# Routed units of two sizes, 9 of 256 rows and 15 of 512, in a two-layer mixture-of-experts kernel

## The edit

A layer now has 24 routed units in place of 23: nine slots of 256 rows first, then fifteen of 512, together 9,984 rows in place of 11,776. An expert's last unit is small when 256 rows or fewer are left for it. Small slots that no such unit fills take the halves of whole units beyond the fifteenth, or padding. The operations of a small unit work on 256 columns; its weights are loaded and split in full. The unit tables are computed for both sizes, with a second set of tables and a choice between them. The loops over units are written out on all engines. The padding behind each expert's rows is 256 rows in place of 512.

```diff
-ROUTED_UNITS = (TOP * TOKENS + EXPERTS * (UNIT - 1)) // UNIT
+HALF = UNIT // 2
+HALVES = (TOP * TOKENS + EXPERTS * (HALF - 1)) // HALF
+HALF_UNITS = EXPERTS + 1
+FULL_UNITS = (HALVES - HALF_UNITS) // 2
+ROUTED_UNITS = FULL_UNITS + HALF_UNITS
 UNITS = BLOCKS + ROUTED_UNITS
+
+
+def slots():
+
+    left = [("half", n) for n in (6, 5, 4, 3, 2, 1, 0, 7, 8)]
+    left += [("full", FULL_UNITS - 1 - n) for n in range(FULL_UNITS)]
+    return left
+
+
+SLOTS = slots()
+SLOT_TILES = [UNIT // P if kind == "full" else HALF // P for kind, _ in SLOTS]
+
+
+def tiles_of(u):
+    return UNIT // P if u < BLOCKS else SLOT_TILES[u - BLOCKS]
+
+
+def cols_of(u):
+    return tiles_of(u) * P
+
+
+def tiles_sent(v):
+    return 16 * sum(SLOT_TILES[v % 2:v:2])
+
+
...
 PAD_UNIT = EXPERTS * REGION
 ROW = D + 2
-PAD_SETS = 4
+PAD_SETS = 6
...
+        count_of, units_of, end_of, base_of, over, passed, moved, step_of = (
+            r[n] for n in ("count_of", "units_of", "end_of", "base_of", "over", "passed", "moved", "step_of"))
+        expert_f, row_f, row_left, expert_left, next_row = (
+            r[n] for n in ("expert_f", "row_f", "row_left", "expert_left", "next_row"))
+        steps = const[:, C_STEP:C_STEP + 2 * EXPERTS]
         region = const[:, C_REGION:C_REGION + EXPERTS]
...
+        index = const[:, C_INDEX:C_INDEX + 2 * ROUTED_UNITS].rearrange("p (l u) -> p l u", l=2)
+        offset = const[:, C_OFFSET:C_OFFSET + 2 * ROUTED_UNITS].rearrange("p (l u) -> p l u", l=2)
         chain.then(dve.tensor_tensor(count_of[:, :], next_row[:, :], region, ALU.subtract))
...
+        chain.then(dve.tensor_tensor(over[:, :, :, :].rearrange("p e l k -> p e (l k)"),
+                                     count_of[:, :].unsqueeze(2).to_broadcast([P, EXPERTS, 2 * EXPERTS]),
+                                     steps.unsqueeze(1).to_broadcast([P, EXPERTS, 2 * EXPERTS]), ALU.is_gt))
+        for l in range(2):
+            last = dve.tensor_reduce(units_of[:, l, :], over[:, :, l, :], AX.X, ALU.add)
+        chain.then(last)
+        chain.then(dve.tensor_tensor(units_of[:, 1, :], units_of[:, 1, :], units_of[:, 0, :], ALU.subtract))
+        for l in range(2):
+            last = dve.tensor_tensor_scan(end_of[:, l, :], self.t["ones"][:, 0:EXPERTS], units_of[:, l, :], 0.0,
+                                          ALU.mult, ALU.add)
+        chain.then(last)
+        dve.scalar_tensor_tensor(out=base_of[:, 1, :], in0=units_of[:, 0, :], scalar=float(UNIT), in1=region,
+                                 op0=ALU.mult, op1=ALU.add)
+        chain.then(dve.tensor_tensor(base_of[:, 0, :], end_of[:, 0, :], units_of[:, 0, :], ALU.subtract))
+        chain.then(dve.scalar_tensor_tensor(out=base_of[:, 0, :], in0=base_of[:, 0, :], scalar=-float(UNIT), in1=region,
                                             op0=ALU.mult, op1=ALU.add))
 
...
+        for l in range(2):
+            dve.tensor_tensor(passed[:, l, :, :], end_of[:, l, :].unsqueeze(1).to_broadcast([P, ROUTED_UNITS, EXPERTS]),
+                              index[:, l, :].unsqueeze(2).to_broadcast([P, ROUTED_UNITS, EXPERTS]), ALU.is_le)
+        chain.then(dve.tensor_tensor(step_of[:, :, :], base_of[:, :, 1:], base_of[:, :, 0:EXPERTS - 1], ALU.subtract))
+        for l in range(2):
+            dve.tensor_reduce(expert_f[:, l, :], passed[:, l, :, 0:EXPERTS - 1], AX.X, ALU.add)
+            last = dve.tensor_tensor(moved[:, l, :, :], passed[:, l, :, 0:EXPERTS - 1],
+                                     step_of[:, l, :].unsqueeze(1).to_broadcast([P, ROUTED_UNITS, EXPERTS - 1]),
+                                     ALU.mult)
+        chain.then(last)
+        for l in range(2):
+            last = dve.tensor_reduce(row_f[:, l, :], moved[:, l, :, :], AX.X, ALU.add)
+        chain.then(last)
+
+        dve.tensor_tensor(expert_left[:, :], expert_f[:, 1, :], expert_f[:, 0, :], ALU.subtract)
+        chain.then(dve.tensor_tensor(row_f[:, :, :], row_f[:, :, :], offset, ALU.add))
+        dve.tensor_tensor(expert_left[:, :], expert_left[:, :], passed[:, 0, :, EXPERTS - 1], ALU.mult)
+        chain.then(dve.tensor_scalar(row_f[:, 1, :], row_f[:, 1, :], base_of[:, 1, 0:1], None, ALU.add))
+        dve.tensor_tensor(r["expert_of"][:, :], expert_f[:, 0, :], expert_left[:, :], ALU.add)
+        chain.then(dve.tensor_tensor(row_left[:, :], const[:, C_PADROW:C_PADROW + ROUTED_UNITS], row_f[:, 1, :],
                                      ALU.subtract))
...
+        chain.then(dve.tensor_tensor(row_left[:, :], row_left[:, :], passed[:, 1, :, EXPERTS - 1], ALU.mult))
+        chain.then(dve.tensor_tensor(row_f[:, 1, :], row_f[:, 1, :], row_left[:, :], ALU.add))
+        chain.then(dve.tensor_tensor(row_left[:, :], row_f[:, 1, :], row_f[:, 0, :], ALU.subtract))
+        dve.tensor_tensor(expert_left[:, :], passed[:, 0, :, EXPERTS - 1], passed[:, 1, :, EXPERTS - 1], ALU.mult)
+        chain.then(dve.tensor_tensor(row_left[:, :], row_left[:, :], passed[:, 0, :, EXPERTS - 1], ALU.mult))
+        dve.tensor_scalar(r["wait_of"][:, :], expert_left[:, :], -1.0, 2.0 * self.f + 2.0, ALU.mult, ALU.add)
+        dve.tensor_tensor(r["row_of"][:, :], row_f[:, 0, :], row_left[:, :], ALU.add)
         dve.tensor_copy(r["fill_row"][:, :], next_row[:, :]).then_inc(self.s["units_ready"], 1)
 
 
...
+def run_steps(step):
+
+    for u in range(UNITS + 2):
         step(u, u)
...
-            sp.dma_start(c["unit_rows"][p][:, :, :], scattered[bass.ds(first, UNIT), :]
+            sp.dma_start(c["unit_rows"][p][:, 0:SLOT_TILES[u], :], scattered[bass.ds(first, SLOT_TILES[u] * P), :]
...
-        with sp.Fori(1, ROUTED_UNITS // 2) as pair:
-            for p in range(2):
-                load(pair * 2 + p, p)
-        for u in range(ROUTED_UNITS // 2 * 2, ROUTED_UNITS):
+        for u in range(2, ROUTED_UNITS):
             load(u, u % 2)
...
-        fill = e % 2 * UNIT
-        eng.dma_start(self.scattered[bass.ds(first, UNIT), :].rearrange("(p j) c -> p j c", p=P),
-                      self.t["a"]["padding"][fill:fill + UNIT, :].rearrange("(p j) c -> p j c", p=P)
+        fill = e * HALF
+        eng.dma_start(self.scattered[bass.ds(first, HALF), :].rearrange("(p j) c -> p j c", p=P),
+                      self.t["a"]["padding"][fill:fill + HALF, :].rearrange("(p j) c -> p j c", p=P)
...
-            for j in range(UT):
+            pool.tensor_tensor(turn[:, u + 1:u + 2], turn[:, 0:1], turn[:, 0:1], ALU.add)
+            for j in range(SLOT_TILES[u]):
...
-                    three_passes(pe, up_bank[k][:, :], hi[:, 0, cols], lo[:, 0, cols], c["x_hi"][p][:, :],
-                                 c["x_lo"][p][:, :]).then_inc(s["up_done"], 1)
+                    n = cols_of(u)
+                    three_passes(pe, up_bank[k][:, 0:n], hi[:, 0, cols], lo[:, 0, cols], c["x_hi"][p][:, 0:n],
+                                 c["x_lo"][p][:, 0:n]).then_inc(s["up_done"], 1)
...
-                    last = three_passes(pe, down_bank[q][:, :], hi1[:, 1, cols], lo1[:, 1, cols],
-                                        c["h_hi"][:, q, k, :], c["h_lo"][:, q, k, :], start=k == 0, stop=k == CHUNKS - 1)
+                    n = cols_of(u - 1)
+                    last = three_passes(pe, down_bank[q][:, 0:n], hi1[:, 1, cols], lo1[:, 1, cols],
+                                        c["h_hi"][:, q, k, 0:n], c["h_lo"][:, q, k, 0:n],
+                                        start=k == 0, stop=k == CHUNKS - 1)
...
-                    act.activation(c["h"][:, k, :], up_bank[k][:, :], ACT.Gelu_apprx_tanh, bias=bias
+                        bias = bias_of[:, u - BLOCKS, k:k + 1]
+                    n = cols_of(u)
+                    act.activation(c["h"][:, k, 0:n], up_bank[k][:, 0:n], ACT.Gelu_apprx_tanh, bias=bias
...
-                    dve.tensor_copy(c["h_hi"][:, p, k, :], c["h"][:, k, :]).then_inc(s["h_high"], 1)
+                    dve.tensor_copy(c["h_hi"][:, p, k, at], c["h"][:, k, at]).then_inc(s["h_high"], 1)
...
-    const[:, C_STEP:C_STEP + EXPERTS] = UNIT * np.arange(EXPERTS)
+    const[:, C_STEP:C_STEP + EXPERTS] = UNIT * np.arange(EXPERTS) + HALF
+    const[:, C_STEP + EXPERTS:C_STEP + 2 * EXPERTS] = UNIT * np.arange(EXPERTS)
     const[:, C_REGION:C_REGION + EXPERTS] = REGION * np.arange(EXPERTS)
-    const[:, C_UNIT:C_UNIT + ROUTED_UNITS] = np.arange(ROUTED_UNITS)[::-1]
+    none = TOP * TOKENS
+    for v, (kind, n) in enumerate(SLOTS):
+        from_end = HALF_UNITS - 1 - n
+        full = n if kind == "full" else FULL_UNITS + from_end // 2 if n else none
+        const[:, C_INDEX + v] = full
+        const[:, C_INDEX + ROUTED_UNITS + v] = n if kind == "half" else none
+        const[:, C_OFFSET + v] = UNIT * full + (from_end % 2 * HALF if kind == "half" else 0)
```

(104 more changed lines are left out.)

3 lines of the change are left out of this document (1 added, 2 removed).

## The program it belongs to

```python
def reference(x, attention weights, ffn weights):          # x: (16, 256, 128)
    x = x + 0.5 * ffn(layernorm(x))
    x = x + retention(layernorm(x))                        # 16 heads, causal decay mask
    x = x + 0.5 * ffn(layernorm(x))                        # the same weights again
    return x

def ffn(x):                                                # D = 128, FF = 512, 8 experts, top 2
    xf = x.reshape(4096, 128)
    routing = softmax(xf @ router_w.T + router_b)
    sel_w, sel_idx = top_k(routing, 2)
    comb = zeros_like(routing).at[row, sel_idx].set(sel_w / sel_w.sum(-1))
    out = gelu(xf @ shared_w1.T + shared_b1) @ shared_w2.T + shared_b2
    for each expert (w1, b1, w2, b2, we):
        out += we[:, None] * (gelu(xf @ w1.T + b1) @ w2.T + b2)
    return out
```

## The kernel as it stood

| | before |
|---|---|
| median of the runs | 817.36 us |
| profiled execution | 821.26 us |
| span of the profile | 819.4 us |
| TensorE busy | 696.2 us (85%) |
| VectorE busy | 667.7 us (81%) |
| ScalarE busy | 505.8 us (62%) |
| GpSimd busy | 526.9 us (64%) |
| mean granted TensorE clock | 0.912 |

### Profiler output for the unedited kernel

How to read it: one execution, slowest core, us unless ns; L and a number is a source line. 1 busy time by engine, 2 the same in 40 slices (tenths; PEclk the granted TensorE clock), 3 DMA queues, 4 the chain that set the end, 5 groups by cost and what they waited for, 6 DMA issues and landing times.

```text
span 819.4 us, 17204 instructions
## 1 busy us (share of the span) xinstructions
PE 696.2 (85%) x4568; PEld 556.7 (68%) x4568; DVE 667.7 (81%) x1760; ACT 505.8 (62%) x1122; POOL 526.9 (64%) x524
## 2 busy tenths in 40 slices
PE   2699689999997089999999998995989999999930
PEld 2578567888885067677767777764767888888820
DVE  5899979999996378989887895763798999999915
ACT  1576458888896165566745663532646788988820
POOL 2677765776777527777657996684753066676670
PEclk9999989999999589999978996975899999999975
DMA  8011555555551500000000000000143455555419
GB/s 285 26 47 47 172 151 156 170 157 170 169 161 55 176 26 27 2 2 2 1 1 22 22 14 15 14 28 10 43 137 99 117 162 166 172 156 170 120 48 307
DMA packets 67707, 78.38 MB, mean 96 GB/s; under 512 B 9121, under 2 KB 49825, under 8 KB 67361
## 3 DMA queue, kind: packets, MB, share of 16 engines
q1 hardware_dynamic: 57152, 52.80, 22.3%
q0 software_dynamic: 9984, 20.60, 7.5%
q10 hardware_dynamic: 512, 4.26, 1.7%
HBM read 54.95 MB, written 28.00 MB: 101 GB/s over the span
## 4 chain that ended last, share of the span: by engine, by line
PE 62%; DVE 18%; issue 6%; POOL 5%; DMA 4%; ACT 2%; SPq 1%; POOLq 0%; DVEq 0%; ACTq 0%
PE m_bank L63 11%; PE m_bank L65 11%; PE m_bank L64 11%; PE r_score L995 5%; PE r_out L1007 3%; DVE r_probs L1302 3%; POOL y_rows L498 3%; PE m_bank L560 2%; PE m_bank L551 2%; PE r_v L1160 2%; PE r_out L1011 2%; DVE m_h_lo L718 1%; DVE m_h_hi L708 1%; PE r_out L1020 1%; POOL scattered L334 1%
## 5 line engine op out<-in xcount | busy, mean ns | idle before, releaser
L498 POOL DMA_INDIRECT y_rows<-m_y,number x184 | 197.3, 1072 | 60.2 <-issue 59.6
L718 DVE TENSOR_TENSOR m_h_lo<-m_h,m_h_hi 128x512 fp32r<-128x512 f32 x248 | 170.6, 688 | 3.4
L630 ACT ACTIVATE m_h<-m_bank,bias_of 128x512 f32<-128x512 f32 x184 | 128.9, 700 | 43.8 <-PE m_bank L65 40.7
L708 DVE CAST m_h_hi<-m_h 128x512 fp32r<-128x512 f32 x248 | 110.4, 445 | 15.4 <-ACT m_h L630 14.2
L915 POOL TENSOR_TENSOR r_factor<-r_o_var,r_power 128x16 f32<-128x16 f32 x32 | 92.9, 2908 | 27.8 <-DVE r_o_var L1328 27.7
L1302 DVE TENSOR_TENSOR r_probs<-r_score,r_mask 128x512 f32<-128x512 f32 x128 | 85.9, 683 | 16.5 <-PE r_score L995 14.5
L334 POOL DMA_INDIRECT scattered<-late_rows,place x64 | 70.8, 1106 | 32.1 <-issue 18.4
L63 PE MATMUL m_bank<-m_x_hi,m_w_hi 128*128 128x512 f32 x184 | 80.6, 438 | 7.6 <-DVE m_x_lo L675 7.6
L334 POOL DMA_INDIRECT scattered<-rows,place x64 | 67.6, 1056 | 24.6 <-issue 17.1
L65 PE MATMUL m_bank<-m_h_hi,m_w_lo 128*128 128x512 f32 x184 | 73.1, 397 | 0.0
L65 PE MATMUL m_bank<-m_x_hi,m_w_lo 128*128 128x512 f32 x184 | 72.9, 396 | 0.0
(11 more groups left out here) (230 smaller groups left out, 1842.2 us busy)
## 6 DMA issues: line engine op xcount, KB each, us to landing
m_unit_rows<-scattered SPq DMA_DIRECT2D x46, 260.0 KB
m_w_raw<-in_experts SPq DMA_DIRECT2D x46, 258.5 KB, 3.2
m_w_raw<-in_experts SPq DMA_DIRECT2D x46, 256.0 KB, 2.7
scattered<-in_padding ACTq DMA_DIRECT2D x16, 260.0 KB
y_in<-y_rows SPq DMA_DIRECT2D x16, 256.0 KB, 3.8
last_y<-y_rows SPq DMA_DIRECT2D x8, 512.0 KB, 7.3
y_rows<-m_y,number POOLq DMA_INDIRECT x184
x<-in_x SPq DMA_DIRECT2D x4, 512.0 KB, 5.5
```

What stands on the lines that cost most here:

```text
L498: pool.indirect_dma_start(y_rows, bass.IndirectOffsetOnAxis(ap=number[p][:, j:j + 1], axis=0), c["y"][p][:, j, :], None).then_inc(s[f"y_se ...
L630: act.activation(c["h"][:, k, :], up_bank[k][:, :], ACT.Gelu_apprx_tanh, bias=bias).then_inc(s["gelu_done"], 1)
L708: dve.tensor_copy(c["h_hi"][:, p, k, :], c["h"][:, k, :]).then_inc(s["h_high"], 1)
L718: dve.tensor_tensor(c["h_lo"][:, p, k, :], c["h"][:, k, :], c["h_hi"][:, p, k, :].bitcast(F32), ALU.subtract).then_inc(s["h_split"], 1)
```

## A guess before measuring

The prediction took the routed stages as bound by throughput, with TensorE and VectorE nearly full; about -7 us in the second layer and -10 us in the first took 817 to 800 us, stated as 801 us, range 791 to 814.

## Timing with the edit

The kernel now needs 0.74% less time.

| | before | after |
|---|---|---|
| median of 20 runs each, measured side by side | 818.51 us | 813.48 us |
| lowest to highest | 813.87 to 822.33 us | 806.39 to 816.77 us |
| ratio after to before, 95% interval | | 0.9926 [0.9901, 0.9951] |
| profiled execution | 821.26 us | 807.28 us |
| span | 819.4 us | 805.5 us |

The kernel became 0.74% faster: 6 us (818.51 x 0.0074), between 4 and 8 us by the interval, where 17 us were forecast. The two profiled executions lie 14 us apart, and that overstates the change.

A forecast was written before the change was run, and what follows sets the result against it.

The forecast's parts named there:

- The first layer's 10 us: First layer, units after the wait for scattered rows: fewer columns save about 10 us; the wait hides the longer tables.
- The small unit was sized at 4.4 us: Routed units of 256 rows: VectorE sets the pace, near 4.4 us a unit, beside TensorE's about 3.3 us.
- The second layer's 7 us: Second layer, where rows wait for nothing: units save 11 us, longer unit tables cost 4 us, net about -7 us.
- The loops: Writing out the loops over units: counted as nothing, since TensorE is already full in them.
- The prediction's own counter-case: Small units held by engine hand-over or weight loads: 6 us each, 3 us saved a layer at most, ending at 819 us.

## Afterwards

### Why the prediction was right about the second layer and wrong about the first

The forecast was 801 us, from a sum of 17 us less than before: 7 us in the second layer and 10 us in the first. The direction was right, the size was not: measured were 6 us, 0.74%. A gain of over 1% had been given a chance of 0.73; what came, a change within 1%, had 0.18. That the measured 813.5 us still lies inside the stated range of 791 to 814 us is luck, as a whole term of the sum was missing.

- **The first layer's 10 us were the step that failed.** The prediction saw that padding units are covered by the wait for the scattered rows. It then still counted nearly the whole saving of a layer for the units behind the wait, without counting those units. Before, three units of 512 rows ran while the rows were on their way, and TensorE waited 0.64 us for the fourth; after, two of 256 run there, and TensorE stands idle for 5.08 us. So 1,024 of the 1,792 rows that a layer lost were padding that had been free. Behind the wait stand 20 large units before, 20 x 6.4 = 128 us, and 7 small with 15 large ones after, 7 x 4.7 + 15 x 6.4 = 129 us: they are 768 rows fewer, but a small unit takes more than half the time of a large one, and that eats the gain. The traces agree: from the start of the first unit behind the wait to that of the last one it is 122.6 us before (123.67 to 246.3) and 122.5 us after (122.50 to 245.0). The layer's units end 1.3 us earlier, nearly all of it because the first unit behind the wait starts 1.2 us earlier. Taking one padding unit out of the kernel before shows the same cause by itself: the first layer ended no earlier (247.7 us), TensorE idled 6.25 us in the unit's place, and the second layer's stretch lost 6.6 us. And with the loads reordered, when small units took 4.15 us, the first layer's last unit started at 241.7 us, 4.6 us earlier than before and not 10. With its own 4.4 us and the 7 small and 15 large units that the trace after shows behind the wait, the prediction would have found 127 us beside 128; how many slots are padding depends on the distribution of the rows, of which the trace before shows only that it needs 20 units of 512.
- **The small unit was sized at 4.4 us, with VectorE setting its pace; it took 4.6 to 4.9 us, and VectorE was busy for 85%.** In the changed kernel the load of the next unit's first weights stood in SyncE's queue behind a load that waits for a later event, and that path, 2.9 us of issue, 3.2 us to land, 0.63 us on ScalarE and the splits on VectorE, took 9.8 us for two units. With the loads issued in the order in which their buffers come free a small unit took 4.15 us at 99% of VectorE, and the kernel 804.34 us, ratio to before 0.9792 [0.9748, 0.9837]. VectorE's work was judged well, but as a bound it wasn't reached: the wait that the loads bring is in none of the sum's terms, as at 6.4 us a unit TensorE is busy all the time and it doesn't show.
- **The second layer's 7 us came about, by terms that were each a little off.** 11 us were counted for the units and 4 us against them for the longer tables. From the first to the last start of a unit 9.6 us were saved (138.8 to 129.2 us), the tables took 6.8 us in place of 4.2, and from the start of the tables to the first unit's start it is 3.1 us more (32.0 to 35.1 us); from the start of the tables to the end of the span the layer is 6.2 us shorter (220.2 to 214.0 us). That the sum comes so close is in part luck: the units gave 1.4 us less than counted, and the tables cost about 1 us less.
- **The loops were worth nothing that shows, as forecast.** Written out alone they gave a ratio of 0.9983 [0.9955, 1.0012].
- **The prediction's own counter-case had the right mechanism at too high a price.** It named the hand-over between the engines or the weight loads as what could hold a small unit, at 6 us each and with 819 us at the end. The weight loads did hold it, at 4.6 to 4.9 us.

The first layer's 1.3 us and the second's 6.2 us make 7.5 us, within the 4 to 8 us of the measured ratio. The main cause of the small gain is that in the first layer most of the removed rows were padding under a wait, which turned into 5.08 us of idle time, and the 7 small units behind the wait took as long as the 5 large ones that they replaced (33 and 32 us). The loads' order is the second, and mending it gave more (11 us by the ratios, 8 us of it seen in the traces) than the change itself had.

### What to carry to other kernels

Work that fills a wait is free, and removing it gives idle time, here followed by a stretch at the lower clock (0.50 to 0.55 granted): count the units that stand behind the wait, before and after, not all of them. When a step becomes shorter, look at every path whose length doesn't shrink with it, here the refill of the weight buffers through one queue, and compare its whole round with the new step; a queue that cost nothing at 6.4 us a step held units at 4.6 to 4.9 us that VectorE could do in 4.15. When loads share a queue, try the order in which their buffers come free; here it gave 11 us by the ratios.

### What the runs showed that was not expected

- Issuing loads costs SyncE's queue itself real time: from the second weights over the rows to the first weights 2.9 us pass in the changed kernel's small units. Two issues take 0.7 us of it (0.33 and 0.38), and the longest pieces of reading the unit's row, its wait and its expert 0.8 us (0.27, 0.28 and 0.26); the rest is shorter pieces and gaps. That is a large part of a step of 4.2 us.
- The retention layer, the same in all kernels, varied between executions: from the last unit's start in the first layer to the first one's in the second, a stretch that also holds the second layer's tables (2.6 us longer after), it took 384.9 us before, 381.6 us after, 389.9 us with the loads reordered, 383.0 us with 22 units and 389.0 us with the loops written out. The mean granted clock from 300 to 550 us was highest, 0.95 and 0.94, in the two shortest of these, and 0.91 to 0.93 in the others. A change of a few microseconds can't be read from two spans; it has to be read from stretches inside the stages that it touches, or from many runs.
